# Four graph layers on one core: the relational layer's tiles in two parts, and scatters with four in flight

## What was changed

The tiles are cut after turn 24 (96 tiles). When these are done, VectorE does for their 96 columns the gate, the sums, the self term, the own rows, the layer norm, the first rows and the rows for the fills, and then goes on with the tiles; the other 100 columns follow behind the last tile. A run of equal destinations that crosses the cut of a partition ends in the second part: its row is kept in a spare column (HEADC) and scattered by itself, to both tables and to the output. The sends no longer wait for tiles but for the send four before; behind them GpSimd issues 96 fills from the first part's rows in the same way, then the gathers, and the other fills (one for the crossing runs, and 100) as before. The cores of the diff:

```diff
@@ -53,10 +53,21 @@
 IN_FLIGHT = 4
 FILLS_LISTING, FILLS_PLACING, FILLS_TURN = 38, 18, 6
+CUT_TURN = 24
+CUT = 4 * CUT_TURN
+HEADC = CUT - 1
+PER_LANE = EC // IN_FLIGHT
+OWN_BEFORE_HEAD = 36
...
@@ -558,7 +577,14 @@
-            listed_tables("l3", OWNT, ((0, EC),))
+            own_rows = tables["l3", "own"].rearrange("(p c) w -> p c w", p=P)
+            first_rows = tables["l3", "first"].rearrange("(p c) w -> p (c w)", p=P)
+            for k, (own, part) in enumerate(((XSW, A), (OWNT, B))):
+                sp.wait_ge(s["l3_own_ready"], k + 1)
+                sp.dma_start(own_rows[:, part, :], own[:, part, :]).then_inc(s["l3_own_stored"], 16)
+                sp.wait_ge(s["l3_first_ready"], k + 1)
+                span = slice(part.start * ROWW, part.stop * ROWW)
+                sp.dma_start(first_rows[:, span], first_f[:, span]).then_inc(s["l3_first_stored"], 16)
...
@@ -1555,6 +1581,22 @@
+            ends, free = c["tmp"][:, A], c["tmp2"][:, 0:EC]
+            link(ts(free, col("kn"), FAR / 2, FAR, ALU.is_lt, ALU.mult))
+            link(tt(free, free, col("dst_out"), ALU.add))
+            link(V.tensor_copy(icols["outF"][:, B], free[:, B]))
+            link(V.scalar_tensor_tensor(out=icols["outF"][:, A], in0=c["head"][:, A], scalar=FAR, in1=free[:, A], op0=ALU.mult, op1=ALU.add))
+            link(tt(ends, c["head"][:, A], c["head"][:, 1:CUT + 1], ALU.subtract))
+            none, picked, found_at = c["st2"][:, 0:1], c["st1"][:, A], c["st2"][:, 1:2]
+            link(V.tensor_reduce(none, ends, AX.X, ALU.add))
+            link(ts(none, none, -FAR, FAR, ALU.mult, ALU.add))
+            for given, out_index in ((free[:, A], head_fill), (c["linear"][:, A], head_row)):
+                link(tt(picked, ends, given, ALU.mult))
+                link(V.tensor_reduce(found_at, picked, AX.X, ALU.add))
+                link(tt(out_index, found_at, none, ALU.add))
+            for k, name in enumerate(("dis", "kn", "dst_out")):
+                link(tt(picked, ends, c[name][:, A], ALU.mult))
+                link(V.tensor_reduce(head_own[:, D + k:D + k + 1], picked, AX.X, ALU.add))
...
@@ -1628,41 +1670,101 @@
                 if last % 2:
                     l2_turn(last - 1, 0, False)
-            l2_turns(0, EC // 4)
+            def gated(out, part, number):
+                ts(c["score"][:, part], c["score"][:, part], float(D) ** -0.5, 0.0, ALU.mult, ALU.max).then_inc(s["tail_ready"], 1)
+                dve.wait_ge(s["gate_made"], number)
+                link(tt(out, Z[:, part, :], bc(MEAN[:, part]), ALU.mult))
+            def running_sums(m, part):
+                link.many([V.tensor_tensor_scan(Z[:, part, f], c["cont"][:, part], m[:, :, f], 0.0, ALU.mult, ALU.add) for f in range(D)])
+            def own_rows(own, part):
+                link(V.tensor_copy(own[:, part, D], c["dis"][:, part]))
+                link(V.tensor_copy(own[:, part, D + 2], c["dst_out"][:, part]))
+                link(V.tensor_copy(own[:, part, D + 1], c["kn"][:, part]))
+            l2_turns(0, CUT_TURN)
+            dve.wait_ge(s["l2_scored"], CUT_TURN + 1)
+            dve.wait_ge(s["l2_done"], CUT + 2)
+            dve.wait_ge(s["l2_xy"], CUT_TURN + 1)
+            gated(MA, A, 1)
+            running_sums(MA, A)
+            link(V.tensor_copy(cut_sum, Z[:, HEADC, :]))
+            link(tt(Z[:, A, :], Z[:, A, :], CUR[:, A, :], ALU.add))
+            ends = c["tmp"][:, A]
+            link(tt(ends, c["head"][:, A], c["head"][:, 1:CUT + 1], ALU.subtract))
+            for given, out_row in ((Z, head_sum), (XD, head_own[:, 0:D])):
+                link(tt(MA, given[:, A, :], bc(ends), ALU.mult))
+                link(V.tensor_reduce(out_row, MA.rearrange("p c f -> p f c"), AX.X, ALU.add))
+            link(V.scalar_tensor_tensor(out=XD[:, A, :], in0=Z[:, A, :], scalar=0.0, in1=XD[:, A, :], op0=ALU.max, op1=ALU.add))
+            link(V.tensor_copy(cut_row, XD[:, HEADC, :]))
+            link(V.tensor_copy(XSW[:, A, 0:D], XD[:, A, :]))
+            own_rows(XSW, A)
+            V.memset(small[:, 2:3], 0.0).then_inc(s["l3_own_ready"], 1)
+            layernorm(XD[:, A, :], HA, MA, w=WA)
+            V.scalar_tensor_tensor(out=Z[:, A, :], in0=HA, scalar=ALPHA, in1=XD[:, A, :],
+                                   op0=ALU.mult, op1=ALU.add).then_inc(s["d_rows_ready"], 1)
+            link(V.tensor_copy(MEAN[:, A], c["dis"][:, A]))
+            link(V.tensor_copy(FIRST[:, A, D], c["kn"][:, A]))
+            tt(FIRST[:, A, 0:D], HA, bc(MEAN[:, A]), ALU.mult).then_inc(s["l3_first_ready"], 1)
+            l2_turns(CUT_TURN, EC // 4)
             dve.wait_ge(s["l2_scored"], EC // 4 + 1)
             dve.wait_ge(s["l2_done"], EC + 2)
-            ts(col("score"), col("score"), float(D) ** -0.5, 0.0, ALU.mult, ALU.max).then_inc(s["tail_ready"], 1)
-            dve.wait_ge(s["gate_made"], 1)
-            link(tt(M, Z, bc(MEAN), ALU.mult))
-            segment_sums(link, M, s["carry_in"], s["carry_out"], 1, None)
+            dve.wait_ge(s["l3_first_ready"], 1)
+            MB = F[:, B, :]
+            gated(MB, B, 2)
+            link(V.scalar_tensor_tensor(out=MB[:, 0, :], in0=cut_sum, scalar=c["cont"][:, CUT:CUT + 1], in1=MB[:, 0, :],
+                                        op0=ALU.mult, op1=ALU.add))
+            running_sums(MB, B)
+            V.tensor_copy(last_row, Z[:, EC - 1, :]).then_inc(s["carry_in"], 1)
+            dve.wait_ge(s["carry_out"], 1)
+            for lo, hi in SUM_CUT[1:]:
+                lo = max(lo, CUT)
+                added = rows(ADDED[:, 0:(hi - lo) * D])
+                link(tt(added, bf(CAR, hi - lo), bc(c["head"][:, lo:hi]), ALU.mult))
+                link(tt(Z[:, lo:hi, :], Z[:, lo:hi, :], added, ALU.add))
             V.memset(small[:, 2:3], 0.0).then_inc(s["tail_ready"], 1)
+            dve.wait_ge(s["l3_own_stored"], 16)
+            link(tt(head_sum, head_sum, CAR, ALU.add))
+            link(V.scalar_tensor_tensor(out=XD[:, HEADC, :], in0=head_sum, scalar=0.0, in1=head_own[:, 0:D], op0=ALU.max, op1=ALU.add))
             def add_self(lo, hi, h):
                 link(tt(h, Z[:, lo:hi, :], h, ALU.add))
                 return V.scalar_tensor_tensor(out=XD[:, lo:hi, :], in0=h, scalar=0.0, in1=XD[:, lo:hi, :], op0=ALU.max, op1=ALU.add)
-            with_fed(add_self)
-            link(V.tensor_copy(OWNT[:, :, 0:D], XD))
-            link(V.tensor_copy(OWNT[:, :, D], col("dis")))
-            link(V.tensor_copy(OWNT[:, :, D + 2], col("dst_out")))
-            V.tensor_copy(OWNT[:, :, D + 1], col("kn")).then_inc(s["l3_own_ready"], 1)
+            with_fed(add_self, feeds_of(CUT, EC))
+            link(V.tensor_copy(OWNT[:, BH, 0:D], XD[:, BH, :]))
+            link(V.tensor_copy(OWNT[:, HEADC, D:OWNW], head_own[:, D:OWNW]))
+            own_rows(OWNT, B)
+            V.memset(small[:, 2:3], 0.0).then_inc(s["l3_own_ready"], 1)
             link(V.memset(kept[:, 0:kept_w], 0.0))
             V.memset(kept_keys, FAR).then_inc(s["l3_zero"], 1)
-            layernorm(XD, Z, XS)
-            link(V.tensor_copy(FIRST[:, :, D], col("kn")))
-            scaled_by(FIRST[:, :, 0:D], Z, col("dis")).then_inc(s["l3_first_ready"], 1)
-            link(ts(col("tmp"), col("kn"), FAR / 2, FAR, ALU.is_lt, ALU.mult))
-            link(tt(icols["outF"][:], col("dst_out"), col("tmp"), ALU.add))
-            dve.wait_ge(s["outs_scattered"], 16 * EC)
-            with_fed(lambda lo, hi, h: V.scalar_tensor_tensor(out=OUT[:, lo:hi, :], in0=h, scalar=ALPHA, in1=XD[:, lo:hi, :],
-                                                              op0=ALU.mult, op1=ALU.add))
+            layernorm(XD[:, BH, :], HB, XS[:, BH, :], w=WB)
+            dve.wait_ge(s["l3_first_stored"], 16)
+            link(V.tensor_copy(FIRST[:, HEADC, D:ROWW], head_own[:, D + 1:D + 2]))
+            link(V.tensor_copy(FIRST[:, B, D], c["kn"][:, B]))
+            link(V.tensor_copy(MEAN[:, HEADC:CUT], head_own[:, D:D + 1]))
+            link(V.tensor_copy(MEAN[:, B], c["dis"][:, B]))
+            tt(FIRST[:, BH, 0:D], HB, bc(MEAN[:, BH]), ALU.mult).then_inc(s["l3_first_ready"], 1)
+            for k in range(IN_FLIGHT):
+                dve.wait_ge(s[f"row_in{k}"], 16 * 2 * PER_LANE)
+            with_fed(lambda lo, hi, h: V.scalar_tensor_tensor(out=OUT[:, HEADC + lo:HEADC + hi, :], in0=h, scalar=ALPHA,
+                                                              in1=XD[:, HEADC + lo:HEADC + hi, :], op0=ALU.mult, op1=ALU.add),
+                     feeds_of(0, WB))
+            for k in range(IN_FLIGHT):
+                dve.wait_ge(s[f"row_in{k}"], 16 * (2 * PER_LANE + CUT // IN_FLIGHT))
             V.memset(small[:, 2:3], 0.0).then_inc(s["d_rows_ready"], 1)
             link(V.memset(got_f, 0.0))
             V.memset(m3_f, 0.0).then_inc(s["l3_cleared"], 1)
-            dve.wait_ge(s["l3_first_ready"], 1)
-            dve.wait_ge(s["l3_first_stored"], 16)
-            dve.wait_ge(s["l3_own_stored"], 16)
+            dve.wait_ge(s["l3_first_ready"], 2)
```

(90 more changed lines are left out.)

## The program it belongs to

```
h = relu(layernorm(x))
# third layer: only nodes with an incoming edge get a value
msg  = sum_b w_comp[etype, b] * (h[src] @ weight[b])
a    = tanh(relu(sum((h[src] @ A1.T + b1) * (h[dst] @ A2.T + b2 + rel[etype])) / sqrt(32)))
nei  = segment_sum(a * msg, dst);  curr = h[src[last edge of dst]] @ w_self
x    = x + relu(where(in_deg > 0, nei + curr, 0))
# fourth layer
h = relu(layernorm(x)); h0 = h
repeat 10 times: h = 0.9 * norm * segment_sum((h * norm)[src], dst) + 0.1 * h0
x = x + h
```

## Where the time went without the edit

| what | value |
| --- | --- |
| median of the timed runs | 2672.78 us |
| profiled execution: own time / span | 2662.25 us / 2660.5 us |
| VectorE busy | 1822.1 us (68%) |
| GpSimd busy | 1421.7 us (53%) |
| ScalarE / TensorE busy | 390.6 us / 342.6 us |
| third layer's tiles | about 1720 to 2041 us of the span |
| GpSimd busy in 1720 to 2041 / 2041 to 2103 / 2432 to 2661 us | 181.00 / 0.00 / 165.79 us |
| VectorE busy in the same stretches | 281.07 / 57.97 / 7.29 us |
| granted TensorE clock in 1720 to 2041 us | 0.64 of full speed |

### Its profile

How to read it: one execution, slowest core, us unless ns; L and a number is a source line. 1 busy time by engine, 2 the same in 40 slices (tenths; PEclk the granted TensorE clock), 3 DMA queues, 4 the chain that set the end, 5 groups by cost and what they waited for, 6 DMA issues and landing times.

```text
span 2660.5 us, 12924 instructions
## 1 busy us (share of the span) xinstructions
PE 342.6 (13%) x2316; PEld 250.2 (9%) x2316; DVE 1822.1 (68%) x3200; ACT 390.6 (15%) x1275; POOL 1421.7 (53%) x1426
## 2 busy tenths in 40 slices
PE   0000001001000000000000001066664000025000
PEld 0000001001000000000000001044443000025000
DVE  8998999758239996892598979988889941321000
ACT  0000010100001201110011200266664210000000
POOL 6567673632773006704677730365562277466776
PEclk9999999999999999999999999956665555555555
DMA  1001012100111004201102210000000120100000
GB/s 20 15 10 29 11 33 90 11 6 4 61 52 45 39 40 170 69 20 32 51 26 88 98 73 0 3 8 7 7 7 3 56 64 10 29 11 10 8 8 8
DMA packets 57643, 88.37 MB, mean 33 GB/s; under 512 B 26387, under 2 KB 49864, under 8 KB 56184
## 3 DMA queue, kind: packets, MB, share of 16 engines
q0 software_dynamic: 44864, 19.00, 5.1%
q1 hardware_dynamic: 6872, 43.31, 4.1%
q10 hardware_dynamic: 5856, 25.60, 2.5%
HBM read 37.41 MB, written 54.76 MB: 35 GB/s over the span
## 4 chain that ended last, share of the span: by engine, by line
DVE 57%; issue 20%; POOL 9%; another core or an unknown queue 5%; PE 4%; ACT 3%; DMA 2%; DVEq 0%; ACTq 0%; SPq 0%; POOLq 0%
DVE mf L589 8%; POOL out L1789 6%; DVE pay L589 3%; DVE pay L1307 3%; DVE psum L1321 3%; DVE psum L1306 3%; DVE outs L589 3%; DVE z L589 2%; DVE psum L618 2%; DVE xs L589 1%; POOL mf L1783 1%; DVE z L1602 1%; DVE mf L1311 1%; PE psum L2234 1%
## 5 line engine op out<-in xcount | busy, mean ns | idle before, releaser
L1789 POOL DMA_INDIRECT out<-outs,i_src x196 | 201.1, 1026 | 266.2 <-DVE outs L1578 113.8
L1783 POOL DMA_INDIRECT xd<-in_x,i_dst x196 | 206.7, 1055 | 110.1 <-DVE mf L589 55.1
L1789 POOL DMA_INDIRECT out<-outs,i_srcX x196 | 197.5, 1008 | 69.3 <-issue 58.9
L1783 POOL DMA_INDIRECT xs<-in_x,i_outS x196 | 196.5, 1003 | 70.4 <-issue 58.7
L589 DVE TENSOR_TENSOR mf<-mf 128x128 f32<-128x128 f32 (+6 forms) x582 | 181.5, 349 | 12.9 <-DVE mf L589 2.2
L2005 ACT ACTIVATE pay<-pay 128x1248 f32<-128x1248 f32 (+1 forms) x63 | 75.6, 1200 | 762.5 <-DVE pay L1307 387.0
L589 DVE TENSOR_TENSOR pay<-psum,pay 128x512 f32<-128x512 f32 x196 | 131.6, 686 | 32.3 <-ACT pay L2095 27.1
L1783 POOL DMA_INDIRECT mf<-l_own_rows,lists x50 | 49.9, 999 | 189.3 <-DMA l_own_rows<-xs 174.3
L1602 DVE TENSOR_REDUCE z<-pay 128x512 f32 (+1 forms) x196 | 132.4, 676 | 0.0
L2234 PE MATMUL psum<-pay 128*128 128x512 f16 x196 | 108.1, 551 | 101.2 <-ACT pay L2080 59.8
L1783 POOL DMA_INDIRECT mf<-l_own_rows,ptr x46 | 46.0, 1001 | 99.1 <-DMA l_own_rows<-pay 85.4
(11 more groups left out here) (521 smaller groups left out, 2748.6 us busy)
## 6 DMA issues: line engine op xcount, KB each, us to landing
outs<-in_x ACTq DMA_DIRECT2D x14, 624.0 KB
out<-outs ACTq DMA_DIRECT2D x14, 624.0 KB
l_first_rows<-mf SPq DMA_DIRECT2D x2, 3234.0 KB
z<-in_x ACTq DMA_DIRECT2D x6, 624.0 KB
out<-z ACTq DMA_DIRECT2D x6, 624.0 KB
l_own_rows<-pay SPq DMA_DIRECT2D x1, 3430.0 KB, 9.5
payload_by_dst<-z SPq DMA_DIRECT2D x1, 3234.0 KB
sums_by_edge<-z SPq DMA_DIRECT2D x1, 3234.0 KB
```

The costliest lines, as they stand in the source:

```text
L1783: G.indirect_dma_start(out=dest(k), out_offset=None, in_=table, in_offset=bass.IndirectOffsetOnAxis(ap=idx[:, k:k + 1], axis=0), bounds_ch ...
L1789: G.indirect_dma_start(out=table, out_offset=bass.IndirectOffsetOnAxis(ap=idx[:, k:k + 1], axis=0), in_=source(k), in_offset=None, bounds_ ...
```

## Expected

The prediction took GpSimd's count of indirect transfers to bound the end of the kernel, and VectorE's work to set the table: 124 us saved less 43 us of delay, 81 us faster, so 2592 us, between 2570 and 2622.

## On the chip

Slower: a run takes 8.2% more time than it did.

The changed kernel takes 2898.9 us (median of 10 runs, 2888.81 to 2923.72) against 2679.78 us before, a ratio of 1.082 (95% interval 1.079 to 1.086): 219 us slower, where 81 us faster had been forecast. The profiled execution has a span of 2891.2 us.

A forecast was written before the change was run, and what follows sets the result against it.

The forecast's parts named there:

- Moving 96 of the 196 fills saves 124 us at the end: GpSimd's closing row of transfers: 96 fills moved into earlier idle time, at 1.29 us each, take 124 us off the tail.
- Four in flight allow a transfer every 1.3 to 1.5 us: GpSimd during the tiles: rows down 4.8 us after the next issue could begin; sends 1671 to about 1945, fills to 2085.
- The first part's work puts some 60 us of VectorE between the tiles: VectorE: half-width products, half the sums and small work, some 60 us; the second part keeps about 33 of today's 58.
- 6 and 2 were forecast: Small delays to the table: 6 us for index work ahead of the tiles, 2 us for the head's scatters.
- the table comes 43 us later: Table of own rows, behind the tiles: 60 + 33 - 58 + 6 + 2 = 43 us later, and all behind it too.
- the sum: Whole kernel: 124 us saved at the end less 43 us for the later table, 81 us faster.
- The strongest way to slower: Early scatters at 2 us each, not 1.4: 292 last to 2255, gathers 145 us late, 2694 us; slower given 0.03.
- 94.6 us of GpSimd lost: GpSimd idle behind the tiles while it sends, 94.6 us, which the forecast counted as room for early fills.

## Afterwards

### Why the prediction was wrong

**The main cause.** Without the wait for tiles GpSimd issues an indirect transfer every 1.29 us through the tiles, first 196 sends, then 96 early fills, and while it does so TensorE finishes a matmul only every 2.8 us: a tile takes 22.4 us, against 1.6 us before. The tiles as a whole grew from 315 to 614 us, 299 us, which swallows the saving of 122 us and more. Letting the sends go, alone, in the kernel before, gave 2888.7 us, beside 2721.2 us for the kernel before on that chip; the same sends with every index out of bounds, so that no row moved, gave 2905.6 us (one execution each). The whole change, with its sends and early fills held off the tiles, took 1.002 of the time before (0.998 to 1.007), so the cut and its extra work are not the cause.

Point by point:

- *Moving 96 of the 196 fills saves 124 us at the end.* Right: from the first gather of own rows to the end it is 122 us less.
- *Four in flight allow a transfer every 1.3 to 1.5 us, so the sends end at about 1945 us.* Right for the sends: 1.37 us on average, the last one issued at 1953. The fills had to wait for the first part's rows, which came only at 2155 because the tiles stood, and ended at 2279, still ahead of the table.
- *The first part's work puts some 60 us of VectorE between the tiles, the second part's takes 33.* Right: 64 and 34.8 us. The index work ahead of the tiles took some 5 us, and the gather follows 3 us behind the head's scatter; 6 and 2 were forecast.
- *So the table comes 43 us later.* This is the step that failed. Counted from the first send, the own rows are gathered 776 us later (1685.9 to 2462.3), against 439 us before (1670.6 to 2109.6): 337 us later, not 43. Nearly all of that is the 299 us by which the tiles grew, a term that the sum put at nothing without a reason: it left the tiles as they had been, 315 us, as if the engines did not care how GpSimd fills its idle time. With the same change, but a small memset on GpSimd behind each transfer, so that one goes every 1.50 us, the kernel takes 0.990 of the time before (0.986 to 0.994), so the direction of the sum holds once TensorE is let go; its size doesn't, since at that pace the tiles still take 358 us.
- *The strongest way to slower: four in flight at 2 us each, 2694 us.* The wrong rival. It looked for the price on GpSimd's own queue; the queue kept its pace (1.37 us a send), and the price was paid by TensorE, which has no part in the sends.

In the kernel before, the sends' waits for tiles looked like 94.6 us of GpSimd lost. They were what spread 196 transfers over the tiles, 1.81 us from one to the next on average. The pace against the time of a tile, from five stretches and kernels:

| GpSimd issues a transfer | us for a tile |
| --- | --- |
| not at all (changed kernel, 1980 to 2030 us) | 1.46 |
| every 1.78 us, evenly (kernel before, sends without a wait, two small memsets behind each) | 1.49 |
| every 1.81 us on average, in bursts (before) | 1.62 |
| every 1.50 us (whole change, one small memset behind each transfer) | 1.85 |
| every 1.29 us (changed kernel, 1780 to 1958 us) | 22.4 |

The trace of before had the sign of it, in a stretch that the forecast didn't read. Early in the kernel TensorE places lists with 46 small matmuls, while GpSimd issues transfers one behind the other, from 645.81 on. All 46 rows have begun by 718.83, and a row by itself lasts 0.20 us; VectorE, which in the kernel waits for the last of them alone, could read the result only at 760.95, 58.2 us after the first, and stood idle for all of it (from 720 us on, DMA moved 12 GB/s). An earlier 46, from 659.80, took 13.5 us. With GpSimd quiet, 50 such matmuls and one behind them were through in 2.8 us, at the same granted clock of 1.00:

```profile
702.76 1.74 PE L2167 MATMUL psum<-outs 128*128 128x48 f16 x39 [22.57 <-DVE small L1145]
...
718.83 0.20 PE L2167 MATMUL psum<-outs 128*128 128x48 f16 x1 [1.21 <-issue]
...
759.80 1.00 POOL L1783 DMA_INDIRECT xs<-in_x,i_outS  x1 [0.30 <-issue]
760.95 0.21 DVE L1152 COPY tmp<-psum 128x48 f32<-128x48 f32 x1 [58.28 <-remote]
...
1208.62 2.52 PE L2167 MATMUL psum<-outs 128*128 128x56 f16 x50 [15.32 <-DVE small L1145]
...
1211.44 0.29 DVE L1019 COPY z<-psum 128x128 f32<-128x128 f32 x1 [2.82 <-PE psum L2154]
```

A consumer that starts long after its matmul's row has ended was the thing to look for. Short rows of transfers did little: in the fourth layer's turns, with six fills in a row in each (42 in 62 us), VectorE got TensorE's 16 products at most 2.4 us behind the end of their rows.

What stays open: why the issue of transfers holds TensorE up. No row need move for it, though the DMA engines still had as many packets to handle (44864 on GpSimd's queue with rows and without), so what GpSimd does to make descriptors isn't told from what they do with them; and the granted clock makes no difference (from 1800 to 1960 us TensorE has 56 matmuls at 1.00 in the changed kernel, and 56 at 0.50 where no rows move). The Trainium skill, "DMA: Bandwidth & Descriptors", section "SWDGE vs HWDGE vs iDMA", says that GpSimd's cores write the descriptors of such transfers into rings that lie in SBUF. No run here tells whether TensorE waits at SBUF or elsewhere. The Trainium skill, "SBUF — State Buffer", section "Who interferes with whom", says "PE and ACT never wait on anyone", of the engines' ports to SBUF. Taken beyond those ports these runs differ: with 123 transfers issued in 160 us and no row moved, TensorE got through 56 matmuls, against 777 in the same stretch of the kernel before. Where between 1.29 and 1.50 us the pace turns from a nuisance to a standstill wasn't tried.

### What to carry to other kernels

Before a queue on GpSimd is let run free under work on TensorE, count what it will issue per microsecond there: a wait that looks like lost time on an engine off the critical path may be what keeps it out of another's way. By these runs long rows of indirect transfers back to back belong in stretches without matmuls, or need a little other work between them; here two memsets of 150 columns behind each send, in place of the wait for tiles, made the kernel before 1.5% faster (0.985, 0.976 to 0.994). To see such a hold-up, take a matmul's end from the first instruction that reads its result, not from its own row.

### What the runs showed of the hardware

- With GpSimd issuing an indirect transfer of 128 rows every 1.29 us, TensorE finished a matmul every 2.8 us (three transposes of 128 columns in 8.31 us, five products of 512 and 112 in 14.09 us); this took some tens of us to build up (ScalarE's wait for the products was 6.5 us at 1761 and 13.5 us at 1802), and ended about 20 us after the last issue (1953 to 1974).
- In the kernel before, 46 matmuls of 48 columns took 58.2 us while GpSimd issued 42 transfers (703 to 761 us), and 50 of 56 columns under 2.8 us while it issued none, both at a granted clock of 1.00.
- The hold-up in the tiles was the same with every index out of bounds: 2905.6 us without rows, 2888.7 us with them, and 56 matmuls in 160 us in both.
- The effect is far from linear in the pace: 22.4 us a tile at 1.29 us between transfers, 1.85 us at 1.50, 1.49 at 1.78, and 1.46 with none.
- TensorE's granted clock had no part in it: in stalled stretches it was 1.00 (changed kernel) and 0.50 (no rows moved), with the same waits of 8 and 13.5 us.
